# Embedding gathers of a DLRM/CIN kernel moved: tile 0 gets buffers of its own, tile 1 is gathered during tile 0, and each tile's gathers are spread evenly

### Which function is being tuned?

```python
def _cin_layer(X0, Xi, W, b):                       # X0: (1024, 39, 16)
    Wr = W.reshape(128, 39, Xi.shape[1])
    return jnp.einsum('hjk,bjd,bkd->bhd', Wr, X0, Xi) + b[None, :, None]

e = jnp.stack([tbl_0[ids[:, 0]], ..., tbl_38[ids[:, 38]]], axis=1)
Xi, res = e, []
for W, b in ((W0, b0), (W1, b1), (W2, b2)):
    Xi = _cin_layer(e, Xi, W, b)
    res.append(Xi.sum(axis=2))
z = jnp.concatenate(res, axis=1)                    # (1024, 384)
h = jnp.concatenate([z, dense_ctx], axis=1)         # (1024, 400)
h = jnp.maximum(h @ W_top1 + b_top1, 0.0)           # 512
h = jnp.maximum(h @ W_top2 + b_top2, 0.0)           # 256
return h @ W_top3                                   # (1024, 1)
```

### What was edited?

Tile 0's indices and rows get buffers of their own (`ids_first`, `emb_first`, semaphore `s_gather_first`). Before its first add GpSimd now issues 39 gathers of tile 0 and 18 of tile 1 (`AHEAD`), and the wait for the first transposes is gone. Lists say how many gathers go with each group: in tile 0, 21 in groups 0 to 7 for tile 1 and 22 from group 9 on for tile 2; in the tiles after it, 17 in groups 0 to 5 for the next tile and 22 from group 7 on for the tile after that. `gather_waits` stands ahead of the first group with gathers for the tile after next, which is group 7 in tiles 1 to 6 (it was 8). `w1_lo` is made in 39 instructions instead of one. `dense` and `wt1_dense` get buffers of their own with 128 rows, of which 112 are zeros. In the start-up, TensorE does `x_stage_two` ahead of `layer0`, and VectorE copies `x_bd` two groups earlier.

```diff
-EARLY = 24
-GATHER_PLACES = [1, 2, 4]
+AHEAD = 18
+NOW_FIRST = [2, 3, 2, 3, 3, 2, 3, 3, 0, 0, 0, 0, 0, 0, 0, 0]
+NEXT_FIRST = [0, 0, 0, 0, 0, 0, 0, 0, 0, 3, 3, 3, 3, 3, 3, 4]
+NOW = [3, 2, 3, 3, 3, 3, 0, 0, 0, 0, 0, 0, 0, 0, 0, 0]
+NEXT = [0, 0, 0, 0, 0, 0, 0, 3, 2, 3, 2, 3, 2, 3, 2, 2]
...
+        ids_first = sb("ids_first", [P, F], I32)
         ids_tile = sb("ids_tile", [P, F], I32)
-        emb = sb("emb", [P, WRAP * D])
+        emb_first = sb("emb_first", [P, WRAP * D])
+        emb = sb("emb", [P, F * D])
         x_f = sb("x_f", [P, P, D])
...
-        spare = x_f[SPARE:SPARE + NDENSE, :, :].rearrange("p b d -> p (b d)")
-        dense, wt1_dense, y_sb = spare[:, 0:P], spare[:, P:P + N1], spare[0:1, P + N1:P + N1 + P]
+        dense = sb("dense", [P, P])
+        wt1_dense = sb("wt1_dense", [P, N1])
+        y_sb = x_f[SPARE:SPARE + 1, :, :].rearrange("p b d -> p (b d)")[:, 0:P]
...
         s_ids = sem("ids_loaded")
+        s_ids_first = sem("first_ids_loaded")
+        s_gather_first = sem("first_gathered")
         s_gather = sem("gathered")
+        s_pad = sem("dense_padded")
         s_w1 = sem("w1_loaded")
...
             def load_ids(t, row=None):
-                wait(sp, s_gather, t, 16 * F, 0)
                 sp.dma_start(ids_tile[:, :], ids[bass.ds(t * P if row is None else row, P), :]).then_inc(s_ids, 16)
-            load_ids(0)
+            sp.dma_start(ids_first[:, :], ids[0:P, :]).then_inc(s_ids_first, 16)
             sp.dma_start(ident[:, :], identity).then_inc(s_const, 16)
...
             sp.dma_start(wt1_z[:, :, :], wt1[0:3 * H, :].rearrange("(l p) n -> p l n", p=P)).then_inc(s_top, 16)
-            sp.dma_start(wt1_dense, wt1[3 * H:3 * H + NDENSE, :]).then_inc(s_top, 16)
             sp.dma_start(wt2_sb[:, :, :], wt2.rearrange("(l p) n -> p l n", p=P)).then_inc(s_top, 16)
...
             sp.dma_start(bt2_sb[:, :], bt2).then_inc(s_top, 16)
+            load_ids(1)
+            sp.wait_ge(s_pad, 2)
+            sp.dma_start(wt1_dense[0:NDENSE, :], wt1[3 * H:3 * H + NDENSE, :]).then_inc(s_top, 16)
...
-                wait(sp, s_gather, t, 16 * F, 16 * F)
+                wait(sp, s_gather, t, 16 * F, 0)
                 sp.dma_start(turned.rearrange("f b d -> b f d"),
-                             emb[:, 0:F * D].rearrange("b (f d) -> b f d", d=D)).then_inc(s_turned, 16)
+                             emb[:, :].rearrange("b (f d) -> b f d", d=D)).then_inc(s_turned, 16)
...
                 wait(sp, s_h1p, t, 1, 0)
-                sp.dma_start(dense, dense_t[:, bass.ds(t * P if row is None else row, P)]).then_inc(s_dense, 16)
+                sp.dma_start(dense[0:NDENSE, :], dense_t[:, bass.ds(t * P if row is None else row, P)]).then_inc(s_dense, 16)
...
-            load_ids(1)
             sp.wait_ge(s_xf, XF)
...
         def _(pool):
-            def gather(t, fields):
+            def gather(to, indices, fields, gathered):
                 for f in fields:
                     nc.gpsimd.indirect_dma_start(
-                        out=emb[:, f * D:(f + 1) * D], out_offset=None, in_=tables[f],
-                        in_offset=bass.IndirectOffsetOnAxis(ap=ids_tile[:, f:f + 1], axis=0),
-                    ).then_inc(s_gather, 16)
+                        out=to[:, f * D:(f + 1) * D], out_offset=None, in_=tables[f],
+                        in_offset=bass.IndirectOffsetOnAxis(ap=indices[:, f:f + 1], axis=0),
+                    ).then_inc(gathered, 16)
...
-                wait(pool, s_ids, t, 16, 16)
-                if isinstance(t, int) and t == 1:
-                    pool.wait_ge(s_x_one, 4)
+                wait(pool, s_ids, t, 16, 0)
                 wait(pool, s_turned, t, 16, -16)
...
             def body(t, first, last):
+                now, ahead = (NOW_FIRST, NEXT_FIRST) if first else (NOW, NEXT)
+                done, begun = F - sum(now), 0
                 for i in range(GPT):
                     total = slabs(i).rearrange("p s h -> p (s h)")
-                    if i == GPT - EARLY // 3 and not last:
+                    if not last and ahead[i] and begun == 0:
                         gather_waits(t + 2)
...
                             scaled[:, (slot - 1) % SLOTS, :] if m == 1 else total, scaled[:, slot, :])
-                        if m in GATHER_PLACES and not last:
-                            n = GATHER_PLACES.index(m)
-                            if i < (F - EARLY) // 3:
-                                gather(t + 1, [EARLY + 3 * i + n])
-                            if i >= GPT - EARLY // 3:
-                                gather(t + 2, [3 * (i - GPT + EARLY // 3) + n])
-            gather_waits(0)
-            gather(0, range(F))
+                        if not last:
+                            n = now[i] * m // POOL_STEPS - now[i] * (m - 1) // POOL_STEPS
+                            gather(emb, ids_tile, range(done, done + n), s_gather)
+                            done += n
+                            n = ahead[i] * m // POOL_STEPS - ahead[i] * (m - 1) // POOL_STEPS
+                            gather(emb, ids_tile, range(begun, begun + n), s_gather)
+                            begun += n
+            pool.wait_ge(s_ids_first, 16)
+            gather(emb_first, ids_first, range(F), s_gather_first)
             gather_waits(1)
-            gather(1, range(EARLY))
+            gather(emb, ids_tile, range(AHEAD), s_gather)
             tiles(pool, body)
...
-            act.wait_ge(s_w1lo, 1)
+            act.wait_ge(s_w1lo, F)
             act.wait_ge(s_w0sum, 1)
...
-                dve.wait_ge(s_gather, 16 * F)
-                nc.vector.tensor_copy(emb[:, F * D:WRAP * D], emb[:, 0:(WRAP - F) * D]).then_inc(s_wrap, 1)
+                dve.wait_ge(s_gather_first, 16 * F)
+                nc.vector.tensor_copy(emb_first[:, F * D:WRAP * D], emb_first[:, 0:(WRAP - F) * D]).then_inc(s_wrap, 1)
...
+            nc.vector.memset(wt1_dense[:, :], 0.0).then_inc(s_pad, 1)
+            nc.vector.memset(dense[:, :], 0.0).then_inc(s_pad, 1)
             nc.vector.memset(x_diag[:, :, :, :, :], 0.0).then_inc(s_diag0, 1)
...
             dve.wait_ge(s_w1hi, 1)
-            nc.vector.tensor_tensor(w1_lo[:, :], w1_raw, w1_hi[:, :].bitcast(F32),
-                                    ALU.subtract).then_inc(s_w1lo, 1)
+            for j in range(F):
+                cols = slice(j * H, (j + 1) * H)
+                nc.vector.tensor_tensor(w1_lo[:, cols], g_sb[:, j, :], w1_hi[:, cols].bitcast(F32),
+                                        ALU.subtract).then_inc(s_w1lo, 1)
             wrap()
...
                 products(0, i + 1)
-                if i == PAIR:
+                if i == 0:
+                    for half in range(2):
+                        x_bd_copy(0, half, two_banks[half])
+                else:
                     x1_low(0, 0)
                     res0_sum(0, 0)
-                    for half in range(2):
-                        x_bd_copy(0, half, two_banks[half])
             dve.wait_ge(s_bias, 2)
...
                     ins = nc.tensor.transpose(one_banks[a][0:WRAP, k * P:(k + 1) * P],
-                                              emb[:, :].rearrange("p (f d) -> p f d", d=D)[:, :, d], ident[:, :])
+                                              emb_first[:, :].rearrange("p (f d) -> p f d", d=D)[:, :, d], ident[:, :])
                 ins.then_inc(s_x_one, 1)
...
                 ins = nc.tensor.matmul(misc[:, m * P:(m + 1) * P], wt1_dense[:, m * P:(m + 1) * P],
-                                       dense, start=False, stop=True)
+                                       dense[:, :], start=False, stop=True)
                 if m == N1 // P - 1:
...
             pe.wait_ge(s_const, 16 * 6)
-            pe.wait_ge(s_gather, 16 * F)
+            pe.wait_ge(s_gather_first, 16 * F)
             pe.wait_ge(s_wrap, 1)
...
                 first_fill(m)
-            pe.wait_ge(s_w0sum, 1)
-            for k in range(KT):
-                layer0(0, 0, k)
...
                 x_stage_two(0, half, two_banks[half])
+            pe.wait_ge(s_w0sum, 1)
+            for k in range(KT):
+                layer0(0, 0, k)
...
             pe.wait_ge(s_xbd, 2)
-            pe.wait_ge(s_w1lo, 1)
+            pe.wait_ge(s_w1lo, F)
             pe.wait_ge(s_w2, 16)
```

### Where does the old version spend its time?

How to read it: one execution, slowest core, us unless ns; L and a number is a source line. 1 busy time by engine, 2 the same in 40 slices (tenths; PEclk the granted TensorE clock), 3 DMA queues, 4 the chain that set the end, 5 groups by cost and what they waited for, 6 DMA issues and landing times.

```text
span 1424.2 us, 26645 instructions
## 1 busy us (share of the span) xinstructions
PE 1314.9 (92%) x6200; PEld 1071.8 (75%) x6200; DVE 1095.7 (77%) x2978; ACT 844.2 (59%) x2833; POOL 1019.1 (72%) x852
## 2 busy tenths in 40 slices
PE   0359999999999999999989999999999999999997
PEld 0247787887878777887778878787778887788876
DVE  2129999689876989678886899769886788958982
ACT  1136676466655666566664666556665666656771
POOL 7689698668975598666986689755986669745660
PEclk9989999999999999999999999999999999999998
DMA  6121311013111121112210031111211122100000
GB/s 219 24 74 45 67 47 46 20 29 71 47 48 43 25 71 43 30 43 48 67 48 22 27 71 47 48 43 24 72 44 28 43 51 65 45 25 22 4 1 0
DMA packets 100438, 65.41 MB, mean 46 GB/s; under 512 B 70854, under 2 KB 77134, under 8 KB 99590
## 3 DMA queue, kind: packets, MB, share of 16 engines
q1 hardware_dynamic: 89513, 60.70, 16.1%
q0 software_dynamic: 10752, 2.77, 2.2%
HBM read 14.04 MB, written 2.24 MB: 11 GB/s over the span
## 4 chain that ended last, share of the span: by engine, by line
PE 75%; POOL 8%; issue 5%; DVE 5%; SPq 2%; DMA 2%; ACT 1%; DVEq 0%; POOLq 0%; ACTq 0%
PE y_act L707 26%; PE y_dve L707 24%; PE cin L698 12%; POOL emb L353 6%; PE misc L741 5%; PE g_ps L731 4%; DVE parts L583 3%; POOL parts L368 2%; DMA ids_tile<-in_ids 2%; SPq L292 2%; PE misc L752 2%; ACT scaled L430 1%; PE misc L762 1%; PE misc L754 1%; PE misc L677 1%
## 5 line engine op out<-in xcount | busy, mean ns | idle before, releaser
L430 ACT ACTIVATE scaled<-y_act,x_bd 128x128 f32<-128x128 f32 x2560 | 720.1, 373 | 477.5 <-PE y_act L707 435.2
L583 DVE SCALAR_TENSOR_TENSOR parts<-y_dve,x_bd,parts 128x128 f32<-128x128 f32 x2432 | 669.4, 341 | 226.5 <-PE y_dve L707 209.4
L368 POOL TENSOR_TENSOR parts<-parts,scaled 128x512 f32<-128x512 f32 x384 | 505.8, 1317 | 138.9 <-ACT scaled L430 126.7
L353 POOL DMA_INDIRECT emb<-in_tbl,ids_tile x336 | 348.4, 1037 | 72.7 <-issue 39.0
L707 PE MATMUL y_act<-w_hi,x_hi 128*128 128x512 f32 x640 | 326.8, 511 | 26.9 <-ACT scaled L430 13.8
L707 PE MATMUL y_dve<-w_hi,x_hi 128*128 128x512 f32 (+1 forms) x640 | 288.8, 451 | 13.2 <-DVE parts L583 12.8
L368 POOL TENSOR_TENSOR parts<-scaled 128x512 f32<-128x512 f32 x128 | 164.6, 1286 | 158.3 <-ACT scaled L430 117.0
L698 PE MATMUL cin<-z,w 117*128 117x256 f32 (+1 forms) x896 | 265.7, 378 | 0.4 <-DVE z L547 0.4
L707 PE MATMUL y_act<-w_lo,x_hi 128*128 128x512 f32 x640 | 255.2, 399 | 0.0
L707 PE MATMUL y_act<-w_hi,x_lo 128*128 128x512 f32 x640 | 254.7, 398 | 0.0
L707 PE MATMUL y_dve<-w_lo,x_hi 128*128 128x512 f32 (+1 forms) x640 | 247.5, 387 | 0.0
(11 more groups left out here) (63 smaller groups left out, 693.4 us busy)
## 6 DMA issues: line engine op xcount, KB each, us to landing
x_lay<-x_f SPq DMA_DIRECT2D x558, 78.0 KB
emb<-in_tbl,ids_tile POOLq DMA_INDIRECT x336
x_diag<-x_bd SPq DMA_DIRECT2D x256, 9.8 KB
g_sb<-in_w_t SPq DMA_DIRECT2D x1, 2496.0 KB, 14.0
w<-in_w_t SPq DMA_DIRECT2D x1, 2496.0 KB, 19.9
turned<-emb SPq DMA_DIRECT2D x7, 312.0 KB, 5.3
x_f<-turned SPq DMA_DIRECT2D x7, 312.0 KB
x_f<-turned SPq DMA_DIRECT2D x7, 128.0 KB
```

The costliest lines, as they stand in the source:

```text
L353: nc.gpsimd.indirect_dma_start(out=emb[:, f * D:(f + 1) * D], out_offset=None, in_=tables[f], in_offset=bass.IndirectOffsetOnAxis(ap=ids_t ...
L368: nc.gpsimd.tensor_tensor(out_, a, b, ALU.add).then_inc(s_pool, 1)
L430: ins = nc.scalar.activation(to[:, k * H:(k + 1) * H], y_act[(AC * i + m) % ACT_BANKS][:, k * H:(k + 1) * H], ACT.Copy, scale=x_bd[:, i, j ...
L583: nc.vector.scalar_tensor_tensor(out=acc, in0=bank[:, k * H:(k + 1) * H], scalar=x_bd[:, i, j:j + 1], in1=acc, op0=ALU.mult, op1=ALU.add). ...
```

### How long did it take before?

| | before |
|---|---|
| median of 3 runs | 1426.35 us (1425.51 to 1426.58) |
| profiled execution, its own time | 1426.04 us |
| span of that execution in the profile | 1424.2 us |
| TensorE (PE) busy | 1314.9 us, 92% of the span |
| VectorE (DVE) busy | 1095.7 us, 77% |
| GpSimd (POOL) busy | 1019.1 us, 72% |
| ScalarE (ACT) busy | 844.2 us, 59% |
| gathers (POOL, L353) | 336, 348.4 us busy |
| mean granted TensorE clock | 0.986 |

### What was expected?

The start-up was taken to hang on GpSimd, with TensorE nearly full elsewhere except at group 7 of middle tiles. 1426.35 - 16 + 48 = 1458 us, forecast as 1456 us, 8 times in 10 between 1430 and 1472 us.

### What happened to the run time?

Run time went up by 2.8%.

The changed kernel takes 1466.22 us (median of 4 runs, 1461.97 to 1468.92) against 1426.18 us before: 1.0276 times the time before, 95% interval 1.0256 to 1.0296. It is slower by 40 us. The profiled execution took 1467.27 us, with a span of 1465.5 us.

The account below looks back on a forecast made before the run.

Parts of the forecast that it names:

- TensorE waits 5.9 us for a slot of ScalarE's ring in each middle tile: Middle tiles, group 8: ScalarE has five slots, so TensorE's third ScalarE chunk, at 659.02 us, waits 5.9 us.
- Some 2 us more for VectorE, 8 us a tile, 48 us in all: Middle tiles: VectorE waits until about 670 us, TensorE's banks fill, some 2 us more; 8 us in each of six tiles.
- 16 us saved in the start-up: Start-up: GpSimd goes straight on with 18 gathers, ending at 80 us, 14 us earlier; 16 us counted with shorter w_lo instructions.
- TensorE starts its products at 75 us anyway: Start-up: TensorE's products begin at 75 us regardless, so nearly all of the 16 us saved should reach the end.
- 39 short instructions give back up to 5 us: Start-up: one gather took 6.07 us beside the single w_lo instruction; 39 short ones may give back up to 5 us.
- The 128-row dense part and the even spread I take as nothing.: Padding the dense part to 128 rows and spreading the gathers evenly were each counted as no change in time.
- The forecast sum of +32 us: Whole kernel: 16 us saved in the start-up against 48 us lost in the middle tiles, 1426.35 - 16 + 48 = 1458 us.

### Why was the prediction right?

Forecast were 1456 us and slower; measured were 1466 us and slower. The main cause is the one forecast: in tiles 1 to 6 GpSimd waits for new indices, and for the copy out of `emb`, before group 7 instead of group 8, while what ends that wait does not move. With that one condition moved in the otherwise unchanged kernel the time went from 1424 to 1467 us; in the changed kernel, moving it back took the time from 1.0276 to 0.9973 of the kernel before, 43 us.

- **TensorE waits 5.9 us for a slot of ScalarE's ring in each middle tile.** Right: the trace shows 5.87 us at the very chunk that was named. It could be read off before, since the old trace had the end of the wait (662.45 us), the start of the group that would now stand behind it (651.95 us) and the depth of the ring.
- **Some 2 us more for VectorE, 8 us a tile, 48 us in all.** The size is about right, 42 to 43 us measured, 7 us a tile, but the reason was wrong and the agreement is in part luck. With the wait moved alone, TensorE's waits for VectorE came to 0.4 us in all from 240 to 1240 us, less than the 5.7 us before. Instead TensorE worked behind the wait at a granted clock of 0.50 (0.62 to 0.69 in the full change), which the forecast left out.
- **16 us saved in the start-up.** In the profiled execution of the full change the first add came only 6.28 us earlier, because TensorE's own first product had moved from 75.06 to 84.22 us. "TensorE starts its products at 75 us anyway" was wrong. It rested on an execution in which four preparing products took 1.02 us; in the profiled executions of the full change and of the five other edited kernels they took 1.90 or 1.91 us, and from the start of TensorE's work to the first product of the tile it was 20.4 to 23.9 us against 16.2 us. By subtraction, all that is neither the wait, the places of the gathers nor the padding is worth about 16 us (0.9786 of the kernel before without the late wait and with other places, 0.9902 with the padding alone). That this is the number forecast is in part luck: between the profiled executions of these two kernels the first adds lie 9.6 us apart and the first adds of tile 7's group 4 15.3 us, so more than a third of it came after the start-up.
- **39 short instructions give back up to 5 us.** Not borne out: with `w1_lo` whole or in pieces the same kernel took 1420.8 and 1420.5 us. A gather was held up for 7.17 us beside the pieces in one execution, and not at all in another.
- **"The 128-row dense part and the even spread I take as nothing."** This is the step that failed, twice, and the two misses partly cancel. The padding saves 14 us (0.9902 when put into the kernel before by itself). The spread costs 27 us, not by its numbers but by its places: it took away the gather after GpSimd's first add of a group, so the second add ran beside VectorE's second z product, which took 1.65 us instead of 0.55 us, and TensorE waited. With the gathers put back after the first add the time fell from 0.9973 to 0.9786 of the kernel before.

In ratios to the kernel before, the parts are: wait +43 us, places +27 us, padding -14 us, the rest -16 us, together +40 us. This agrees with the measured +40 us by construction, since the rest is what the other three leave over; the wait alone was measured from both sides (42 and 43 us). The forecast sum of +32 us lacked the +13 us of the two terms taken as nothing, and had about 5 us too much for the wait.

### What carries over to other kernels?

When a wait is moved ahead of other work, look in the old trace for what ends it. If that event doesn't move with it, the distance between the two is the new stall, and the depth of the rings behind tells how much reaches the bound engine (here 5.9 of 10.5 us, and 7 us with what follows it). An order of instructions on an engine that isn't the bound may still keep it from colliding with another one: a gather between two adds was what let VectorE through. And a time read from the start-up of one trace may not hold in the next execution: here the first product of the tile came at 75.06 us in the trace before, on which the forecast leaned.

### What did the runs show of the hardware that was not expected?

- A product over 16 rows between products over 128 rows cost more than one over 128 rows filled with zeros: from the start of such a block to the next product it was 1.17 us against 0.81 us, with 32 blocks in the kernel, and the whole kernel became 14 us faster. The Trainium skill, "TensorEngine Tiling (Array Packing)", section "Key Properties", says that changing the tiling mode drains TensorE. The 0.36 us could be such a drain, but no run here shows that a 16-row product is such a change, or tells a drain from another cause.
- TensorE's preparing products in the start-up took 1.02 or 1.91 us for four in executions with nearly the same start-up: 1.02 us in the kernel before and 1.91 us with only the padding added, where TensorE began 1.2 us earlier. The granted clock of the profile reads 1.00 in both stretches; only the durations show it. With the wait alone added the four took 1.91 us too, and there the granted clock reads 0.50.
- 39 VectorE instructions without a pause between them (7.97 us in all) went with a gather of 7.17 us, as one long one of 5.36 us did with a gather of 6.07 us; the gathers behind them took 0.94 us. In another execution of the same start-up, beside 8.16 us of such pieces, every gather took 0.94 or 0.95 us.
